# Second attention: inverse deviations by Ln and Exp, statistics merged per group, expert results added three groups ahead

### What is the reference?

```python
# x: (128, 64, 128) float32, context: (128, 64, 128)
x = x + attention0(layernorm(x), ctx)     # 16 heads of 8, causal and padding masks
x = x + experts0(layernorm(x))            # 16 experts, each token to its best 2, gelu
x = x + attention1(layernorm(x), ctx)     # 2 heads of 64, boolean mask
x = x + experts1(layernorm(x))            # 8 experts, each token to its best one, and a shared one, silu

def layernorm(x, eps=1e-5):
    m = mean(x); v = var(x)               # over the 128 features
    return (x - m) / sqrt(v + eps)
def attention1(x, ctx):
    q, k, v = x @ Wq, ctx @ Wk, ctx @ Wv
    return softmax(where(mask, q @ k.T * 64**-0.5, -inf)) @ v @ Wo
```

### What was edited?

The seven small operations for two groups give way to `bn_aggr` per tile, the square root and the reciprocal to Ln and Exp(-0.5 y) on ScalarE for each group. One table set with both functions is loaded once, so `warm` goes. VectorE starts the loop after three groups have been added, and adds group G+3 in iteration G instead of G+5. Mean and inverse deviation live in small ring buffers of two groups.

```diff
-            def statistics(G):
+            def statistics(G, m):
                 dve.wait_ge(taken, 2 * K * (G + 1))
+                settle(dve, passed)
                 for u in range(2):
-                    dve.bn_stats(R.stats[:, 2 * G + u, :], R.x[:, 2 * G + u, :]).then_inc(comb_st, 1)
-            def halves_joined(D): ...
-            def halves_scaled(D): ...
-            def variance(D): ...
-            def inverse(D):
-                t = bass.ds(DUO * D, DUO)
-                dve.wait_ge(sd_done, D + 1)
+                    dve.bn_stats(comb[:, m, u, :], R.x[:, 2 * G + u, :]).then_inc(comb_st, 1)
+
+            def aggregate(G, m):
+                dve.wait_ge(comb_st, 2 * G + 2)
                 settle(dve, passed)
-                dve.reciprocal(R.rstd[:, t], R.rstd[:, t]).then_inc(rstd_ready, 1)
-                dve.wait_ge(rstd_ready, D + 1)
-
-            def norm(G):
+                for u in range(2):
+                    last = dve.bn_aggr(mv[:, m, u, :], comb[:, m, u, :])
+                last.then_inc(var_done, 1)
+
+            def norm(G, m):
+                dve.wait_ge(rstd_ready, G + 1)
+                settle(dve, passed)
                 if needed(G):
                     dve.wait_ge(xk_done, G)
...
-            for D in range(2):
-                for G in range(2 * D, 2 * D + 2):
-                    for k in range(K):
-                        add_result(k, G, G, 0)
-                    statistics(G)
-                halves_joined(D)
-                halves_scaled(D)
-                variance(D)
-            inverse(0)
-            norm(0)
-            norm(1)
-            for k in range(K):
-                add_result(k, 4, 0, 1)
-            statistics(4)
+            for G in range(AHEAD):            # AHEAD = 3
+                for k in range(K):
+                    add_result(k, G, G, 0)
+                statistics(G, G % 2)
+                if G == 2:
+                    norm(0, 0)
+                    norm(1, 1)
+                aggregate(G, G % 2)
...
                     if within(G + 2, NG):
-                        if g % 2 == 0:
-                            inverse(2 * i + g // 2 + 1)
-                        norm(G + 2)
-                    if within(G + 5, NG):
-                        add_result(0, G + 5, (g + 1) % NB, i + 1 + (g + 1) // NB)
+                        norm(G + 2, g % 2)
+                    if within(G + AHEAD, NG):
+                        add_result(0, *coming)
...
-                    if within(G + 5, NG):
-                        statistics(G + 5)
+                    if within(G + AHEAD, NG):
+                        statistics(G + AHEAD, (g + AHEAD) % 2)
...
                             dve.bn_stats(R.stats[:, 2 * (G - 2) + u, :], R.x[:, 2 * (G - 2) + u, :]).then_inc(st_done, 1)
+                    if within(G + AHEAD, NG):
+                        aggregate(G + AHEAD, (g + AHEAD) % 2)
...
         def _(act):
-            def deviation(D):
-                act.wait_ge(var_done, D + 1)
-                t = bass.ds(DUO * D, DUO)
-                act.activation(R.rstd[:, t], R.rstd[:, t], ACT.Sqrt, bias=R.eps[:, 0:1]).then_inc(sd_done, 1)
+            def deviation(G, m):
+                act.wait_ge(var_done, G + 1)
+                act.activation(log_var[:, m, :], mv[:, m, :, 1], ACT.Ln, bias=R.eps[:, 0:1]).then_inc(log_ready, 1)
+                act.wait_ge(log_ready, G + 1)
+                act.activation(rstd[:, m, :], log_var[:, m, :], ACT.Exp, scale=-0.5).then_inc(rstd_ready, 1)
...
+            act.preload_act_table_set("natural_log_exp_and_others")
...
-                    if m == 0 and within(G + 2, NG):
-                        deviation(2 * i + g // 2 + 1)
+                    if within(G + 2, NG):
+                        deviation(G + 2, m)
...
-                    if m == 0 and within(G + 2, NG):
-                        act.activation(warm[:, :], R.eps[:, 0:1], ACT.Exp)
```

More of the change, by code:

```diff
@@ L686, in layer1_attention @@
     NG, NB, K = GROUPS, 4, N.top
-    DUO = 4
+    AHEAD = 3
     with ExitStack() as ctx:
@@ L694, in layer1_attention @@
         share = sb("share", [P, 2, TILES])
-        half = sb("half", [P, DUO])
-        warm = sb("warm", [P, 1])
+        comb, mv = sb("comb", [P, 2, 2, 6]), sb("mv", [P, 2, 2, 2])
+        log_var, rstd = sb("log_var", [P, 2, 2]), sb("rstd", [P, 2, 2])
         ctxT = sb("ctxT", [P, NB, GT])
@@ L709, in layer1_attention @@
         out_cols = ps_o[:, 0:2 * (P + H1)].rearrange("p (u c) -> p u c", u=2)
-        mean = lambda k, t: R.stats[:, t, 3 * k + 1]
-        m2 = lambda k, t: R.stats[:, t, 3 * k + 2]
         loaded = [sem(f"loaded{g}") for g in range(NB)]
@@ L715, in layer1_attention @@
         share_link, e_ready, taken, comb_st = sem("share_link"), sem("e_ready"), sem("taken"), sem("comb_st")
-        link, var_done, sd_done, rstd_ready = sem("link"), sem("var_done"), sem("sd_done"), sem("rstd_ready")
+        var_done, log_ready, rstd_ready = sem("var_done"), sem("log_ready"), sem("rstd_ready")
         hide_ready, passed = sem("hide_ready"), sem("passed")
@@ L761, in add_result @@
                                              ALU.mult, ALU.add).then_inc(taken, 1)
-            def statistics(G):
+            def statistics(G, m):
                 dve.wait_ge(taken, 2 * K * (G + 1))
+                settle(dve, passed)
                 for u in range(2):
-                    dve.bn_stats(R.stats[:, 2 * G + u, :], R.x[:, 2 * G + u, :]).then_inc(comb_st, 1)
-            def halves_joined(D):
-                t = bass.ds(DUO * D, DUO)
[L772 to L777, removed]
-                t = bass.ds(DUO * D, DUO)
[L779 to L787, removed]
-            def inverse(D):
-                t = bass.ds(DUO * D, DUO)
-                dve.wait_ge(sd_done, D + 1)
-                settle(dve, passed)
-                dve.reciprocal(R.rstd[:, t], R.rstd[:, t]).then_inc(rstd_ready, 1)
-                dve.wait_ge(rstd_ready, D + 1)
-            def norm(G):
+                    dve.bn_stats(comb[:, m, u, :], R.x[:, 2 * G + u, :]).then_inc(comb_st, 1)
+            def aggregate(G, m):
+                dve.wait_ge(comb_st, 2 * G + 2)
+                settle(dve, passed)
+                for u in range(2):
[4 more added lines that the diff above has]
+                settle(dve, passed)
                 if needed(G):
@@ L799, in norm @@
                 for u in range(2):
-                    dve.tensor_scalar(xn[:, u, :], R.x[:, 2 * G + u, :], R.mean[:, bass.ds(2 * G + u, 1)], R.rstd[:, bass.ds(2 * G + u, 1)],
+                    dve.tensor_scalar(xn[:, u, :], R.x[:, 2 * G + u, :], mv[:, m, u, 0:1], rstd[:, m, u:u + 1],
                                       ALU.subtract, ALU.mult).then_inc(xn_ready, 1)
@@ L811, in _ @@
             dve.wait_ge(share_link, 4)
-            for D in range(2):
-                for G in range(2 * D, 2 * D + 2):
-                    for k in range(K):
-                        add_result(k, G, G, 0)
-                    statistics(G)
-                halves_joined(D)
-                halves_scaled(D)
-                variance(D)
-            inverse(0)
-            norm(0)
-            norm(1)
-            for k in range(K):
-                add_result(k, 4, 0, 1)
-            statistics(4)
+            for G in range(AHEAD):
[6 more added lines that the diff above has]
+                aggregate(G, G % 2)
             def body(i):
                 for g in range(NB):
[L829 to L832, removed]
+                    G = NB * i + g
+                    coming = (G + AHEAD, (g + AHEAD) % NB, i + (g + AHEAD) // NB)
                     if within(G, NG):
@@ L842, in body @@
                         last.then_inc(h_done, 1)
-                    if duo_added:
-                        halves_scaled(D)
                     if within(G, NG):
@@ L865, in body @@
                         dve.tensor_tensor(R.x[:, t, :], ps_y[:, 0:GT].rearrange("p (u c) -> p u c", u=2), R.x[:, t, :], ALU.add).then_inc(x_done, 1)
-                    if within(G + 5, NG):
+                    if within(G + AHEAD, NG):
                         for k in range(1, K):
-                            add_result(k, G + 5, (g + 1) % NB, i + 1 + (g + 1) // NB)
+                            add_result(k, *coming)
                     if within(G - 1, NG):
@@ L886, in body @@
                             dve.bn_stats(R.stats[:, 2 * (G - 2) + u, :], R.x[:, 2 * (G - 2) + u, :]).then_inc(st_done, 1)
-            rounds(dve, body, NG // NB, last=2)
+                    if within(G + AHEAD, NG):
+                        aggregate(G + AHEAD, (g + AHEAD) % 2)
+            rounds(dve, body, NG // NB)
             body(NG // NB)
@@ L919, in masks @@
                 act.activation(hide[:, g % 2, :, :], mask[:, g, :, :], ACT.Identity, scale=3e38, bias=R.hidden[:, 0:1]).then_inc(hide_ready, 1)
+            act.preload_act_table_set("natural_log_exp_and_others")
             act.wait_ge(share_link, 1)
```

(3 more changed lines are left out.)

### What did one profiled run look like?

How to read it: one execution, slowest core, us unless ns; L and a number is a source line. 1 busy time by engine, 2 the same in 40 slices (tenths; PEclk the granted TensorE clock), 3 DMA queues, 4 the chain that set the end, 5 groups by cost and what they waited for, 6 DMA issues and landing times. The chain is left out here.

```text
span 1110.8 us, 28350 instructions
## 1 busy us (share of the span) xinstructions
PE 870.6 (78%) x9347; PEld 733.5 (66%) x9347; DVE 681.1 (61%) x2306; ACT 622.5 (56%) x1336; POOL 528.7 (48%) x651
## 2 busy tenths in 40 slices
PE   1789897888888850499999357777786988959997
PEld 0477676676766740499999235555554888949996
DVE  3777788787877752344444358888864466425554
ACT  1688677776766710366666248888885652213332
POOL 4022274474644646322222577766400254727776
PEclk9999899998988955699999768999987999979999
DMA  5000010110113403244344223222203023444441
GB/s 187 16 16 12 17 50 30 36 44 26 47 33 119 134 20 121 81 132 135 130 136 128 80 64 80 72 73 71 55 14 139 32 81 120 144 131 138 141 141 36
DMA packets 65776, 90.54 MB, mean 82 GB/s; under 512 B 21996, under 2 KB 45936, under 8 KB 65168
## 3 DMA queue, kind: packets, MB, share of 16 engines
q1 hardware_dynamic: 46576, 48.44, 14.4%
q0 software_dynamic: 17664, 40.41, 11.2%
q10 hardware_dynamic: 1440, 0.43, 0.2%
HBM read 52.64 MB, written 37.63 MB: 81 GB/s over the span
## 5 line engine op out<-in xcount | busy, mean ns | idle before, releaser
L747 POOL DMA_INDIRECT a_got<-f_rows_out,f_pos_i x128 | 123.0, 961 | 50.0 <-issue 33.4
L1160 POOL DMA_INDIRECT f_rows_in<-f0r_xn_all,f_pos_i x128 | 125.7, 982 | 39.2 <-issue 33.5
L1517 POOL DMA_INDIRECT out<-f1e_y,f1e_ids x80 | 83.8, 1047 | 46.2 <-DVE f1e_y L1560 26.5
L1520 POOL DMA_DIRECT2D f_rows_out<-f0e_y x80 | 43.3, 541 | 124.5 <-DVE f0e_y L1563 124.5
L512 ACT ACTIVATE a_prT<-a_ps_t 128x512 f32<-128x512 f32 x128 | 70.8, 595 | 50.6 <-PE a_ps_t L595 50.3
L595 PE MATMUL a_ps_t<-ident,a_pr 128*128 128x128 f32 x512 | 76.6, 295 | 25.3 <-ACT a_xnT L537 21.1
L1160 POOL DMA_INDIRECT f_rows_in<-f1r_xn_all,f_pos_i x64 | 62.5, 976 | 68.0 <-DVEq L1218 31.3
L1606 ACT ACTIVATE f0e_hT<-f0e_ps_h,f0e_w 128x256 f32<-128x256 f32 x160 | 67.1, 470 | 40.8 <-PE f0e_ps_h L1635 40.8
L595 PEld LDWEIGHTS a_ps_t<-ident,a_pr 128*128 128x128 f32 x512 | 60.2, 150 | 44.8 <-issue 37.5
L1563 DVE TENSOR_TENSOR f0e_y<-f0e_ps_y,f0e_w 128x256 f32<-128x256 f32 x80 | 34.0, 424 | 90.4 <-PE f0e_ps_y L1645 90.4
L1645 PEld LDWEIGHTS f0e_ps_y<-f0e_w,f0e_hT 128*128 128x128 f32 x640 | 84.0, 192 | 4.3 <-ACT f0e_hT L1606 0.2
(11 more groups left out here) (263 smaller groups left out, 2159.2 us busy)
## 6 DMA issues: line engine op xcount, KB each, us to landing
f1e_x<-f_rows_in SPq DMA_DIRECT2D x40, 272.0 KB, 2.7
f0e_x<-f_rows_in SPq DMA_DIRECT2D x80, 128.0 KB, 2.0
f_rows_out<-f0e_y POOLq DMA_DIRECT2D x80, 128.0 KB, 2.0
a_ctxT<-in_ctxT SPq DMA_DIRECT2D x64, 128.0 KB, 2.1
f_w<-in_f_w SPq DMA_DIRECT2D x16, 257.0 KB
x_sb<-in_x SPq DMA_DIRECT2D x4, 1024.0 KB, 5.2
f_w<-in_f_w SPq DMA_DIRECT2D x8, 384.0 KB, 6.1
f_rows_in<-f1r_blank SPq DMA_DIRECT2D x9, 272.0 KB
```

What stands on the lines that cost most here:

```text
L747: pool.indirect_dma_start(got[:, n, k, :], None, N.rows_out, bass.IndirectOffsetOnAxis(ap=N.pos_i[:, k, t:t + 1], axis=0)).then_inc(arrive ...
L1160: pool.indirect_dma_start(N.rows_in, bass.IndirectOffsetOnAxis(ap=N.pos_i[:, k, t:t + 1], axis=0), self.xn_all[:, t, :], None).then_inc(se ...
L1517: pool.indirect_dma_start(rows_of_out, bass.IndirectOffsetOnAxis(ap=ids[:, n, u:u + 1], axis=0), y[:, n, u, :], None, bounds_check=B * S - ...
```

### What were the times without the change?

| what | before |
|---|---|
| median of 3 runs | 1110.99 us |
| profiled execution: its time, its span | 1112.48 us, 1110.8 us |
| PE, DVE, ACT, POOL busy, whole span | 870.6, 681.1, 622.5, 528.7 us |
| second attention: first gather begins, last statistics begin | 623.89 us, 844.88 us |
| DVE, ACT, POOL busy in 700 to 720 us of the span | 16.94, 17.46, 15.34 us |
| ACT table loads in 580 to 790 us, by line | L895 12, L945 12, L922 1 |
| 128 gathers of the second attention (L747 POOL) | 123.0 us busy, 50.0 us idle before them |

### What happened to the run time?

The edit saved 2.4% of the run time.

The kernel after takes 1085.35 us (median of 8 runs, 1082.12 to 1088.21), against 1111.3 us before; the ratio is 0.976, with a 95% interval of 0.9741 to 0.978. The profiled execution took 1084.44 us, with a span of 1082.8 us. The forecast was 1090 us, within 1078 to 1101.

A forecast was written before the change was run, and what follows sets the result against it. The prediction took ScalarE's order of work to hold the second attention's iterations. From 1111.3 us, 31 x 0.48 = 15 us from the loop and 6 us from the start, together 21 us, gave 1090 us, range 1078 to 1101.

The forecast's parts named there:

- ScalarE's order holds the loop: Second attention: no engine is full, ScalarE's order of work holds the iterations; 4.80 us without a root, 5.83 us over all.
- The price of Ln and Exp: Ahead of the evacuations in every iteration: the pair costs 0.5 to 0.6 us, making 5.35 us each.
- What the loads cost: Iterations with a root: a 1.28 us table load and 0.30 us root ahead of the evacuations, a second load behind them.
- The start: Before the first iteration: normalization starts near 642 instead of 647.95 us, 6 us gained, all on the path.
- VectorE about even, behind ScalarE: VectorE loses seven operations and a reciprocal per two groups, gains two short merges per group; it stays behind ScalarE.
- The way to a slower kernel: Ln waits for VectorE's last-placed merge, adding 0.9 us to each iteration's 5.35: 1118 us; chance of slower 0.06.

### Why was the prediction right, and where its sizes were off?

The main cause is that two table loads leave ScalarE's order in every second iteration. With the square root and reciprocal of the kernel before replaced by Ln and Exp alone, everything else as it was, the kernel took 1084.47 us, ratio 0.9749 (0.9713 to 0.9784), as much gain as the whole change with its 1085.35 us. With two table loads put back into every second iteration of the changed kernel it took 1121.01 us, and its loop (the 31 steps from the first to the last iteration) grew from 159.51 to 192.53 us.

**ScalarE's order holds the loop: right.** The forecast read 4.80 us for an iteration without root and put the longer ones down to the loads and the root ahead of evacuations that TensorE waits for. With Ln and Exp alone, the loop of 31 steps fell from 180.70 to 153.45 us. The Trainium skill, "ScalarE: Activation LUTs", section "Table sets: the hidden batching unit", says that one set holds both ln and exp; the trace agrees, with a single load in the stage after the change where there had been one at its start and 30 for the root and its `warm`.

**The price of Ln and Exp: 0.55 us forecast, 0.41 us measured.** The forecast priced the pair like two roots of 0.30 us, less a little. Ln takes 0.28 us and Exp 0.20, and Ln starts before the mask ahead of it has ended, so the first evacuation moves back by only 0.41 us. The loop gave back 21.2 us where 15 were forecast, and two terms share the difference. The 28 full iterations took 5.25 us on the mean rather than 5.35, which is 2.9 us. The forecast also priced the first two steps and the last at 5.35 us each, where the pipeline fills and empties; they took 4.48, 4.53 and 3.61 us, which is 3.4 us. Together that covers the 4.65 us between 1090 and 1085.35; the rest is within the spread of the runs (1082.12 to 1088.21 us).

**What the loads cost: the total was right, one part of it was not named.** The forecast took the average of 5.83 us an iteration as ScalarE's doing alone. Behind the first iteration, 6 of the 14 with a root took 6.52 us on the mean and 8 took 7.51. With Ln and Exp alone they take 5.21. So the loads and the root, less what the new pair costs, are 14 x 1.31 = 18 us, and the longer ones 8 x 0.99 = 8 us more. These are the iterations in which TensorE, after a wait of 1.4 to 2.2 us for the evacuation behind the load, ran on at a lower granted clock: 0.76 to 0.78 on the mean of each of the 8, against 1.00 in each of the 6. With that wait filled by 1.9 us of spare projections, roots and loads left in place, the granted clock was 1.00, none of the 14 took longer than 6.66 us, and the kernel took 0.9955 of its time (0.9938 to 0.9973). The average held both parts and the change removes both, so the sum did not suffer; that was luck, since the forecast did not ask whether the clock would come back.

**The start: 6 us forecast, 6.0 measured.** In the changed kernel normalization could begin behind the third group instead of the fourth, and the 8.1 us from there to the first iteration stayed (640.87 to 648.98 us). With everything one group further ahead, the first iteration came 5.0 us later and the loop kept its length.

**VectorE about even, behind ScalarE: right, with little to spare.** Over the loop VectorE was busy for 146.63 us before and 142.45 after. After the change it waits 0.4 us in front of an iteration: its merge ends at 720.74 us, ScalarE's mask at 721.03, and the mask is added from 721.13.

```profile
720.51 0.23 DVE L773 BATCH_NORM_AGGREGATE a_mv<-a_comb 128x2 f32<-128x6 f32 x2
721.13 0.48 DVE L815 SCALAR_TENSOR_TENSOR a_pr<-a_hide,a_s 128x128 f32<-128x128 f32 x2 [0.39 <-issue]
```

Doing every merge twice added 1.3 us to the loop, not the 6 us that work on the path would have cost.

**The way to a slower kernel, a loop closed through the merge at the end of VectorE's iteration: it did not occur.** The merge ends at 720.74 us, and Ln, behind the mask in ScalarE's order, starts at 720.93 without a wait. With the merge ready a whole iteration earlier the loop was 159.33 us instead of 159.51.

**What the forecast did not ask: whether each part pays.** Merging and inverting for each group puts Ln and Exp into all iterations instead of half of them. Against the kernel with only the functions exchanged, that costs 159.51 - 153.45 = 6.06 us of the loop, about what the earlier start brings (31.41 - 25.62 = 5.8 us). The two cancel, and the exchange of functions is the whole measured gain. Keeping the inverse for two groups with the earlier start was not tried.

### What carries over to other kernels?

Where one engine alternates between two functions, look for a set that holds replacements for both, and price the switch in the order of that engine: here 2.57 us of loads cost an iteration 1.5 us, since a wait of 1.15 us behind them took in the rest. Look at the granted TensorE clock iteration by iteration before an average is put down to one engine: a wait that an evacuation causes can be paid for again after it ends. And when a change has several parts, time them apart; two of these cancelled each other.

### What did the runs show of the hardware?

Spare matmuls made a kernel faster. Before, TensorE waited 1.70 us ahead of the output projection at 727.74 us, and in the same iteration two projections that otherwise take 0.60 us took 1.06 us and the scores 1.04 us instead of 0.66:

```profile
727.74 0.71 PE L1018 MATMUL a_y<-w1wo,a_aoT 128*128 128x128 f32 x4 [1.70 <-ACT a_aoT L938]
...
730.44 1.06 PE L965 MATMUL a_xk<-a_ctxT,w1wk 128*128 128x256 f32 x2
731.43 1.04 PE L996 MATMUL a_s<-kx,a_qT 128*64 128x128 f32 x8
```

The granted clock was 1.00 (2.4 GHz) from 728.0 to 728.5 us, and 0.50 (1.2 GHz) from 729 to 732 us. With the wait filled, the projections and the scores stayed at 0.60 and 0.66 us. Not every such wait was followed by a lower clock: before the change 8 of 14 were, of 1.4 to 2.2 us, and 6 of 1.5 to 1.7 us were not; with loads put back 10 of 14 were. What picks them stays open.

A switch of tables cost just the load: the mask ended at 725.59 us, the load ran from 725.61 to 726.89, and the root began at 726.91. The Trainium skill, "ScalarE: Activation LUTs", section "What ACT_TABLE_LOAD costs", gives about 1283 ns for the load, which every row here shows, and about 1380 ns for a drain beside it, which no row here shows; the measured gaps are 0.02 us. A load of the set that is active already took the same 1.28 us.
